# A recommendation tower on one core: two more lookup tables kept on chip, pair products in narrow column tiles, and another way to build masks

## The chip, the core and the metric

One core of one Trainium2 chip runs the whole program. The metric is device time of one execution in microseconds (us); the kernel before takes 456.42 us, the median of three runs (455.27 to 456.6). "PE" is TensorE, "DVE" VectorE, "ACT" ScalarE, "POOL" GpSimd, "SP" SyncE, which issues DMAs here.

## What is computed

For each of 2048 samples, 26 embedding rows of 128 numbers are looked up, one from each of 26 tables, and stacked under the sample's dense row, so that 27 rows of 128 numbers stand there. All 351 scalar products of two different rows (the "pairs") are taken, and dense row, pairs and dense row again go through a three-layer network. All of it is in fp32.

```python
e = jnp.stack([tbl_0[ids[:, 0]], ..., tbl_25[ids[:, 25]]], axis=1)          # 2048 x 26 x 128
combined = jnp.concatenate([dense[:, None, :], e], axis=1)                  # 2048 x 27 x 128
interactions = jnp.einsum('bfd,bgd->bfg', combined, combined)
z = jnp.concatenate([dense, interactions[:, iu, ju]], axis=1)               # iu, ju: upper triangle, 351 pairs
h = jnp.concatenate([z, dense], axis=1)
h = jnp.maximum(h @ W_top1 + b_top1, 0.0)                                   # 607 -> 512
h = jnp.maximum(h @ W_top2 + b_top2, 0.0)                                   # 512 -> 256
y = h @ W_top3                                                              # 256 -> 1
```

The tables have 1000 (seven of them), 1250 (nine), 12500 or 125000 rows.

## The kernel before

The batch is cut into 16 tiles of 128 samples and 8 blocks of two tiles. Two blocks make a turn; the first and the last turn are written out and the two in the middle are a hardware loop (`turns`).

**Gathered tables.** Nineteen tables stay in HBM. For each tile POOL issues 19 indirect DMAs (line 281), each of which fetches 128 rows into a slot of `rows`. There are four slots, one for each tile of a turn, and a slot is refilled when PE has transposed it. That makes 16 x 19 = 304 gathers.

**Kept tables.** The seven tables of 1000 rows (`SMALL`) lie on chip, 125 partitions x 8 chunks of rows, split into a high and a low part (`table_hi`, `table_lo`) whose sum is the fp32 value, so that PE can use its one-pass fp32r form. DVE builds a mask for each chunk (`onehot`, line 525): a comparison of the ids, less the partition's first row, with the number of the chunk. The ids lie in SBUF as fp32 (`ids_f`), 256 samples wide. `select` (line 604) multiplies chunk and mask, 16 matmuls for a table and block, and ACT copies the result into `X` (line 360, `select_out`).

**X.** `X[128 dims, 256 samples, 27 features]` holds a block. `transposes` (line 631) turns the gathered rows of a tile, 20 matmuls with the identity, in groups of one to four features that ACT and DVE copy into `X` (lines 333 and 463).

**Pairs.** `gram` (line 664) multiplies four samples at a time: 4 x 27 = 108 weight columns by 4 x 26 = 104 moving columns. In the 108 x 104 result only the four diagonal blocks are wanted. As fp32 matmuls they run as two passes each, so 512 products stand as 1024 instructions in the trace. `gram_out` copies the diagonal blocks into `grams`, in four nested copies for each bank on ACT and DVE; `unfold` (line 677) turns them on PE, `unfold_group_out` copies the rows into `pairs`, and `pair_transposes` (line 691) turns these once more, so that the 351 pairs lie on partitions.

**Layers.** Layers 1 and 2 (lines 698, 732 and 758) take three fp32r products for each fp32 one, from parts that ACT (high) and DVE (low) make; layer 3 (line 775) is plain fp32. In every block PE's queue has, in this order, the selects of the block mixed with `unfold`, `pair_transposes`, layers 1 and 2 of the block before, then tile 1's transposes, layer 3, and the grams. Each engine works its own queue in order, and semaphores join them.

Of the kernel before, what the change touches and what calls it, by code (L numbers as in the profile page):

```python
# [4 lines left out]
P = 128  # L5
BATCH = 2048
DIM = 128
FEATS = 27
TILE = 128
TILES = 4  # L10
BLOCK = 2 * TILE
PAIR_ROWS = FEATS * (FEATS - 1) // 2
TURNS = BATCH // (TILES * TILE)
HID1, HID2 = 512, 256


SMALL = [2, 6, 7, 13, 16, 18, 24]
LARGE = [f for f in range(FEATS - 1) if f not in SMALL]
SMALL_ROWS = 1000
CHUNKS = 8  # L20
ROWS_P = SMALL_ROWS // CHUNKS
NS, NL = len(SMALL), len(LARGE)
RAW_PARTS = [(0, 112), (112, ROWS_P)]

GROUPS = [(0, 1, 3), (4, 1, 3), (9, 1, 4), (13, 2, 2), (16, 2, 3), (21, 1, 4), (26, 1, 1)]
NG = len(GROUPS)
GROUPS_ACT = range(0, NG, 2)
GROUPS_DVE = range(1, NG, 2)  # L30


PART_GROUPS = [0, 5, 6]
GATHERED = [max(sum(cnt for _, _, cnt in GROUPS[:g]) - 1, 0) for g in PART_GROUPS] + [NL]
PARTS = [b - a for a, b in zip(GATHERED, GATHERED[1:])]

COLS = FEATS - 1
QUADS = BLOCK // 4
QF = 4 * FEATS
QB = 4  # L40
GRAMS = QUADS // (2 * QB)
GRAMS_AHEAD = 3


GRAMS_DVE = [0, 1, 5]
GRAMS_ACT = [0, 2, 3, 4, 6, 7]
LAST_GRAMS_DVE = [0, 1, 3, 5, 7]
LAST_GRAMS_ACT = [0, 2, 4, 6, 7]

UNF = [list(range(f, min(f + 8, COLS))) for f in range(0, COLS, 8)]  # L50
UNF_DVE, UNF_ACT = [2], [0, 1, 3]
LAST_UNF_DVE, LAST_UNF_ACT = [1, 3], [0, 2]

K1 = [(k, min(P, PAIR_ROWS - k)) for k in range(0, PAIR_ROWS, P)]
M1, M2 = HID1 // P, HID2 // P


TR_BANKS = [0, 1, 2, 3]
SEL_BANKS = [2, 3]
GRAM_BANKS = [4, 6, 4, 6, 0, 4, 6, 0]  # L60
UNF_BANKS = [4, 5, 6, 7]
PT_BANKS = [4, 5, 6]
M1_BANKS = [7, 4, 5, 6]
LAST_M1_BANKS = [2, 3, 0, 1]
M2_BANKS = [7, 4]
M3_BANK = 7


def pair_offset(f):
    return f * (FEATS - 1) - f * (f - 1) // 2  # L70


def dlrm_kernel(nc, dense, ids, ids_small, tables, w1, b1, w2, b2, w3, identity, minus_first_row, out):
# [4 lines left out]
    dense_v = dense.rearrange("(r t p) d -> r t p d", t=TILES, p=TILE)  # L78
    ids_v = ids.rearrange("(r t p) f -> r t p f", t=TILES, p=TILE)
    ids_small_v = ids_small.rearrange("f (r h b) -> r h f b", h=2, b=BLOCK)  # L80

    out_v = out.rearrange("(r h b) o -> r h o b", h=2, b=BLOCK)
    NU, NK = len(UNF), len(K1)

    ctx = ExitStack()
    with ctx:  # L86
# [771 lines left out]
```

## Time and profile before

| | |
|---|---|
| median of three runs | 456.42 us |
| the profiled execution | 450.74 us |
| its span from first to last instruction | 448.9 us |
| busy: PE, DVE, ACT, POOL | 372.6, 245.8, 259.6, 320.7 us |
| instructions: PE matmuls, DVE, ACT, POOL | 3048, 754, 596, 308 |
| HBM read | 33.95 MB |
| granted clock of PE, mean over the span | 0.947 |

An engine's busy time is the time in which one of its instructions ran. Matmuls are pipelined, and a row's "mean" is the duration of one from its start to its modelled end. A train of them takes less each than that mean; its cost is read from the start times of the timeline, or as busy time by count.

### The profile page before, as it was taken

How to read it: one execution, taken by the hardware profiler on the slowest of the kernel's cores; microseconds unless marked ns; L12 is line 12 of the kernel's file. 1: busy time of each engine (PE TensorE's matmuls, PEld its weight loads, DVE VectorE, ACT ScalarE, POOL GpSimd, SP SyncE). 2: the span in 40 equal slices, each digit the busy share in tenths (PEclk: the TensorE clock that was granted, in tenths of full speed). 3: DMA queues.
4: the chain of work that ended last, by engine and by line, in shares of the span. 5: the costliest groups of instructions: out<-in, count | busy, mean ns of one | idle time of the engine just before them, and what ended most of it. 6: DMA issues, size and time to landing. Idle time of an engine off the chain costs nothing.

```text
span 448.9 us, 8603 instructions
## 1 busy us (share of the span) xinstructions
PE 372.6 (83%) x3048; PEld 347.0 (77%) x3048; DVE 245.8 (55%) x754; ACT 259.6 (58%) x596; POOL 320.7 (71%) x308
## 2 busy tenths in 40 slices
PE   0053988899999989968999969988799869998868
PEld 0053887898899879956899769976799659996767
DVE  0076658744964487515774556725665247835452
ACT  0333539845884578544784558653694438744572
POOL 5787777677778777877777777877778777777200
PEclk9995989999999999998899969998899988999899
DMA  3898462247212521272216621152212411122000
GB/s 58 195 254 233 89 111 53 56 68 119 68 44 59 118 67 49 50 120 56 60 47 75 114 60 53 41 109 73 61 49 57 115 53 50 47 54 54 23 1 0
DMA packets 24680, 34.37 MB, mean 77 GB/s; under 512 B 8440, under 2 KB 18304, under 8 KB 24650
## 3 DMA queue, kind: packets, MB, share of 16 engines
q1 hardware_dynamic: 14906, 14.03, 17.8%
q0 software_dynamic: 9728, 19.94, 16.7%
q8 instruction: 18, 0.29, 0.3%
q14 instruction: 12, 0.10, 0.1%
q10 hardware_dynamic: 16, 0.01, 0.0%
HBM read 33.95 MB, written 0.01 MB: 76 GB/s over the span
## 4 chain that ended last, share of the span: by engine, by line
POOL 60%; issue 19%; PE 8%; DMA 5%; SPq 4%; ACT 2%; DVE 2%; POOLq 0%
POOL rows L281 60%; DMA rows<-in_tbl 4%; SPq L237 3%; PE ps L664 3%; PE ps L604 3%; PE ps L732 1%; ACT grams L333 1%; ACT pairs L333 1%; PE ps L758 1%; DMA rows<-in_tbl,idx 1%; DVE X L463 0%; DVE grams L463 0%; DVE onehot L525 0%; SPq L221 0%; POOLq L86 0%
## 5 line engine op out<-in xcount | busy, mean ns | idle before, releaser
L281 POOL DMA_INDIRECT rows<-in_tbl,idx x304 | 320.5, 1054 | 97.9 <-issue 94.6
L664 PEld LDWEIGHTS ps<-X 128*108 128x108 f32 x1024 | 109.2, 188 | 11.3 <-issue 4.7
L664 PE MATMUL ps<-X 128*108 128x104 f32 x1024 | 113.1, 273 | 4.6 <-DVE X L463 1.9
L525 DVE TENSOR_SCALAR onehot<-ids_f 125x256 fp32r<-125x256 f32 x448 | 100.3, 297 | 18.8 <-PE ps L604 17.8
L333 ACT COPY grams<-ps 54x208 f32<-54x208 f32 (+6 forms) x188 | 89.4, 494 | 23.0 <-PE ps L664 18.4
L604 PE MATMUL ps<-onehot,table_hi 125*128 125x256 f32 x448 | 67.4, 295 | 35.7 <-DVE onehot L525 35.6
L604 PEld LDWEIGHTS ps<-onehot,table_hi 125*128 125x128 f32 x448 | 59.6, 198 | 36.9 <-issue 34.9
L463 DVE COPY X<-ps 128x384 f32<-128x384 f32 (+2 forms) x48 | 43.2, 931 | 80.3 <-PE ps L631 80.0
L333 ACT COPY X<-ps 128x384 f32<-128x384 f32 x64 | 52.1, 907 | 47.1 <-PE ps L631 47.1
L631 PE MATMUL ps<-ident,rows 128*128 128x128 f32 x320 | 51.3, 296 | 30.4 <-DMA rows<-in_tbl,idx 26.7
L631 PEld LDWEIGHTS ps<-ident,rows 128*128 128x128 f32 x320 | 37.8, 149 | 41.8 <-issue 24.7
L604 PE MATMUL ps<-onehot,table_lo 125*128 125x256 f32 x448 | 64.3, 287 | 0.0
L360 ACT COPY X<-ps 128x256 f32<-128x256 f32 x56 | 37.4, 697 | 45.1 <-PE ps L604 44.9
L463 DVE COPY grams<-ps 108x208 f32<-108x208 f32 (+3 forms) x104 | 46.6, 448 | 29.5 <-PE ps L664 26.1
L604 PEld LDWEIGHTS ps<-onehot,table_lo 125*128 125x128 f32 x448 | 59.4, 197 | 0.0
L333 ACT COPY pairs<-ps 64x104 f32<-64x104 f32 (+8 forms) x142 | 30.7, 216 | 2.6 <-PE ps L677 0.9
L467 DVE TENSOR_TENSOR h_lo<-grams,h_hi 128x256 fp32r<-128x256 f32 x32 | 13.5, 424 | 21.5 <-ACT grams L378 21.2
L698 PE MATMUL ps<-pairs_T_hi,w1p_hi 128*128 128x256 f32 (+1 forms) x84 | 23.8, 283 | 0.0
L698 PE MATMUL ps<-pairs_T_hi,w1p_lo 128*128 128x256 f32 (+1 forms) x84 | 23.8, 283 | 0.0
L698 PE MATMUL ps<-pairs_T_lo,w1p_hi 128*128 128x256 f32 (+1 forms) x84 | 23.8, 283 | 0.0
L376 ACT ACTIVATE h_hi<-ps,b_sb 128x256 fp32r<-128x256 f32 x28 | 13.3, 475 | 17.8 <-PE ps L698 17.8
L467 DVE TENSOR_TENSOR table_lo<-X,table_hi 125x1024 fp32r<-125x1024 f32 x6 | 7.4, 1225 | 26.2 <-ACT table_hi L341 26.2
(61 smaller groups left out, 345.2 us busy)
## 6 DMA issues: line engine op xcount, KB each, us to landing
ids_f<-in_ids_small SPq DMA_DIRECT2D x8, 896.0 KB, 13.5
rows<-in_tbl,idx POOLq DMA_INDIRECT x304, 3.6
X<-in_tbl SPq DMA_DIRECT2D x6, 448.0 KB
rows<-in_dense SPq DMA_DIRECT2D x16, 64.0 KB, 3.1
grams<-in_w SPq DMA_DIRECT2D x2, 256.0 KB, 14.6
rows<-in_w SPq DMA_DIRECT2D x2, 256.0 KB
rows<-in_w SPq DMA_DIRECT2D x1, 512.0 KB, 6.1
rows<-in_tbl SPq DMA_DIRECT2D x1, 448.0 KB
```

The costliest lines, as they stand in the source:

```text
L237: sp.dma_start(raw[n][p0:p1], table[p0:p1]).then_inc(s_raw[n], 16)
L281: nc.gpsimd.indirect_dma_start(out=rows[:, t, 1 + i, :], out_offset=None, in_=tables[f], in_offset=bass.IndirectOffsetOnAxis(ap=idx[:, t, ...
L333: return nc.scalar.copy(dst, src)
L360: nc.scalar.copy(X[:, :, 1 + SMALL[n]], ps[:, SEL_BANKS[(h * NS + n) % 2], 0:BLOCK]).then_inc(s_sel_out, 1)
L376: nc.scalar.activation(h1_hi[:, m, :], ps[:, M1_BANKS[m], 0:BLOCK], ACT.Relu, bias=b1_sb[:, m:m + 1]).then_inc(s_h1_hi, 1)
L463: return nc.vector.tensor_copy(dst, src)
L467: nc.vector.tensor_tensor(lo, x, hi.bitcast(fp32), ALU.subtract).then_inc(landed, 1)
L525: last = nc.vector.tensor_scalar(onehot[0:ROWS_P, i % 2, c, :], ids_f[0:ROWS_P, n, :], float(c), None, ALU.is_equal)
L604: last = nc.tensor.matmul(ps[:, SEL_BANKS[i % 2], 0:BLOCK], part[0:ROWS_P, n, c, :], onehot[0:ROWS_P, i % 2, c, :], start=part is table_hi ...
L631: last = nc.tensor.transpose(ps[:, TR_BANKS[i % 4], j * TILE:(j + 1) * TILE], rows[:, t, slot[f0 + j * step], :], ident[:, :])
L664: last = nc.tensor.matmul(ps[0:QF, GRAM_BANKS[k] + b, j * 4 * COLS:(j + 1) * 4 * COLS], X[:, s0:s0 + 4, :].rearrange("p b s -> p (b s)"), ...
L698: last = nc.tensor.matmul(dst, w, x, start=s, stop=e)
```

## The change

It is a new program for the same result. What differs:

- **Nine tables on chip** (`CHUNKS`): the seven of 1000 rows with 8 chunks of 125 rows, and the tables 1 and 3 of 1250 rows with 10 chunks. That is 76 chunks in place of 56, and 17 gathers for a tile in place of 19. The gathers have three slots in place of four.
- **Masks.** ACT writes the row numbers (ids less the partition's first row) of two tables at a time into a PSUM bank (`row_numbers`), and DVE compares from PSUM (`mask`). The masks go through a ring of 20 chunks. In block 0 ACT makes the last two masks of each table (`last_masks`).
- **Pair products in column tiles.** One product for each sample, 32 weight columns by 26 moving columns; the four samples of a set go to the four 32-partition groups of a PSUM bank. A block has 4 units of 64 samples, each issued in quarters of 16 samples, and between the quarters stand parts of layer 2, transposes or selects.
- **No grams tile, no unfold.** DVE transposes 32 x 32 blocks out of the four PSUM banks straight into `pairs`, one instruction for each of 26 features (`fold`). The instructions overwrite one another's leading columns, so each waits for its neighbour. `pair_transposes` then has 6 matmuls for a block in place of 12.
- **Layer 1's bias** is a row of the weights. DVE makes the low part of h1 from PSUM in one instruction (`h1_rest`), so that ACT writes only the high part.
- The hardware loop is gone; all eight blocks are written out. The output DMA is issued by SP.

```diff
-SMALL = [2, 6, 7, 13, 16, 18, 24]
+CHUNKS = {2: 8, 6: 8, 7: 8, 13: 8, 16: 8, 18: 8, 24: 8, 1: 10, 3: 10}
+SLOTS = 3
+RING = 20
+AHEAD = 4

-        for c in range(CHUNKS):
-            last = nc.vector.tensor_scalar(onehot[0:ROWS_P, i % 2, c, :], ids_f[0:ROWS_P, n, :],
-                                           float(c), None, ALU.is_equal)
+        made = nc.vector.tensor_scalar(onehot[0:ROWS_P, q % RING, :], ps[0:ROWS_P, ID_BANKS[i // 2 % 2], half],
+                                       float(c), None, ALU.is_equal)

-        for j in range(QB):
-            s0 = 4 * (2 * QB * k + QB * b + j)
-            last = nc.tensor.matmul(
-                ps[0:QF, GRAM_BANKS[k] + b, j * 4 * COLS:(j + 1) * 4 * COLS],
-                X[:, s0:s0 + 4, :].rearrange("p b s -> p (b s)"),
-                X[:, s0:s0 + 4, 0:COLS], start=True, stop=True)
+    def gram(n, u, q):
+        for j in range(q * UNIT // 4, (q + 1) * UNIT // 4):
+            for s in range(4):
+                b = (u // 2) * TILE + s * QUADS + (u % 2) * UNIT + j
+                a = PAD + b * FEATS - LEAD
+                last = nc.tensor.matmul(
+                    ps[32 * s:32 * s + 32, GRAM_BANKS[u], j * COLS:(j + 1) * COLS],
+                    X_flat[:, a:a + 32], X[:, b, 0:COLS], start=True, stop=True)

+    def fold(n, i):
+        f = FOLDS[i]
...
+        if f not in (COLS - 1, SPLIT - 1):
+            dve.wait_ge(s_fold, COLS * n + FOLDS.index(f + 1) + 1)
+        src = ps[:, GRAM_BANKS[0]:GRAM_BANKS[-1] + 1, 0:UNIT * COLS].rearrange(
+            "p u (q f) -> p u q f", f=COLS)[:, :, :, f]
+        a = fold_column(f)
+        nc.vector.transpose(pairs[:, :, a:a + 32], src).then_inc(s_fold, 1)

+    def row_numbers(k):
...
+        shifted(ps[0:ROWS_P, bank, :], ids_i[0:ROWS_P, k % ID_BUFS, :], ACT.Identity, c0, 0).then_inc(s_idp, 1)
```

PE's order in a block n from the second on (t = 2n; DVE's is below it):

```diff
+    select(n, 2)
+    select(n, 3)
+    pair_transposes(n - 1)
+    select(n, 4)
+    layer1(n - 1, 0)
+    select(n, 5)
+    layer1(n - 1, 1)
+    select(n, 6)
+    transposes(t, 0)
...
+    layer2(n - 1, 0)
+    for q in range(4):
+        gram(n, 0, q)
+        layer2(n - 1, 1, q, q + 1)
...
+    for i in range(COLS):
+        fold(n - 1, i)
+    masks(n, 4, AHEAD)
+    pairs_T_rest(n - 1)
+    masks(n, 5)
+    masks(n, 6)
+    h1_rest(n - 1, 0, M1_BANKS[0])
```

## Rows read from the trace of the kernel before

**Rows 1.** The page: busy time of each engine, share of the span, instructions.
```profile
PE 372.6 (83%) x3048; PEld 347.0 (77%) x3048; DVE 245.8 (55%) x754; ACT 259.6 (58%) x596; POOL 320.7 (71%) x308
```

**Rows 2.** The page: the chain that ended last, by engine.
```profile
POOL 60%; issue 19%; PE 8%; DMA 5%; SPq 4%; ACT 2%; DVE 2%; POOLq 0%
```

**Rows 3.** Groups of instructions by line: count, then busy us and mean ns.
```profile
L281 POOL DMA_INDIRECT rows<-in_tbl,idx x304 | 320.5, 1054 | 97.9 <-issue 94.6 <-DMA idx<-in_ids 2.9 <-PE ps L631 0.3
L664 PE MATMUL ps<-X 128*108 128x104 f32 x1024 | 113.1, 273 | 4.6 <-DVE X L463 1.9 <-ACT grams L333 1.0 <-DVE grams L463 0.6
L525 DVE TENSOR_SCALAR onehot<-ids_f 125x256 fp32r<-125x256 f32 x448 | 100.3, 297 | 18.8 <-PE ps L604 17.8
```

**Rows 4.** Timeline of POOL: start us, us; two gathers in a row, one long, the last.
```profile
4.78 0.95 POOL L281 DMA_INDIRECT rows<-in_tbl,idx  x1 [0.30 <-issue]
6.03 0.94 POOL L281 DMA_INDIRECT rows<-in_tbl,idx  x1 [0.30 <-issue]
...
280.56 0.94 POOL L281 DMA_INDIRECT rows<-in_tbl,idx  x1 [0.30 <-issue]
281.80 1.96 POOL L281 DMA_INDIRECT rows<-in_tbl,idx  x1 [0.30 <-issue]
...
285.31 3.73 POOL L281 DMA_INDIRECT rows<-in_tbl,idx  x1 [0.30 <-issue]
...
417.88 0.94 POOL L281 DMA_INDIRECT rows<-in_tbl,idx  x1 [0.30 <-issue]
```

**Rows 5.** Timeline of DVE in the same stretch, 280 to 292 us.
```profile
280.49 1.55 DVE L463 COPY pairs<-ps 64x40 f32<-64x40 f32 x8
281.95 1.69 DVE L525 TENSOR_SCALAR onehot<-ids_f 125x256 fp32r<-125x256 f32 x8
284.61 1.08 DVE L467 TENSOR_TENSOR pairs_T_lo<-ps,pairs_T_hi 128x256 fp32r<-128x256 f32 x3 [0.97 <-ACT pairs_T_hi L369]
285.62 3.31 DVE L525 TENSOR_SCALAR onehot<-ids_f 125x256 fp32r<-125x256 f32 x16
```

**Rows 6.** Timeline of PE, 106 to 158 us, at full clock.
```profile
106.66 1.02 PE L775 MATMUL ps<-h,w_sb 128*1 128x256 f32 x4
...
112.55 1.47 PE L631 MATMUL ps<-ident,rows 128*128 128x128 f32 x12
...
115.50 6.62 PE L664 MATMUL ps<-X 128*108 128x104 f32 x64
...
124.95 1.12 PE L604 MATMUL ps<-onehot,table_lo 125*128 125x256 f32 x8
125.91 1.12 PE L604 MATMUL ps<-onehot,table_hi 125*128 125x256 f32 x8
...
132.98 1.04 PE L691 MATMUL ps<-ident,pairs 64*128 64x64 f32 x12
```

**Rows 7.** Windows: us, then busy us (count) of PE, PEld, DVE, ACT, POOL; clock.
```profile
106.00:158.00 52.00, 50.68 (x442) 46.83 (x441) 33.31 (x100) 34.02 (x82) 40.66 (x38) 1.00 0.34 82
```

**Rows 8.** Groups by line, shapes apart, of DVE: busy us, mean ns.
```profile
L463 DVE COPY X<-ps 128x512 f32<-128x512 f32 x16 | 18.7, 1170 | 28.1 <-PE ps L631 28.1
L467 DVE TENSOR_TENSOR table_lo<-X,table_hi 125x1024 fp32r<-125x1024 f32 x6 | 7.4, 1225 | 26.2 <-ACT table_hi L341 26.2
L507 DVE TENSOR_SCALAR grams<-ps,b_sb 128x256 f32<-128x256 f32 x4 | 1.9, 482 | 3.6 <-ACT h_hi L385 3.6
```

**Rows 9.** The same of ACT.
```profile
L360 ACT COPY X<-ps 128x256 f32<-128x256 f32 x56 | 37.4, 697 | 45.1 <-PE ps L604 44.9
L341 ACT CAST table_hi<-X 125x1024 fp32r<-125x1024 f32 x6 | 6.3, 1043 | 9.1 <-DMA X<-in_tbl 9.1
L376 ACT ACTIVATE h_hi<-ps,b_sb 128x256 fp32r<-128x256 f32 x28 | 13.3, 475 | 17.8 <-PE ps L698 17.8
```

**Rows 10.** Timeline of the head and the tail, ACT and PE.
```profile
17.37 1.28 ACT L337 ACT_TABLE_LOAD   x1 [17.37 <-DMA ids_f<-in_ids_small]
...
34.67 1.04 ACT L341 CAST table_hi<-X 125x1024 fp32r<-125x1024 f32 x1 [1.71 <-DMA X<-in_tbl]
36.81 1.04 ACT L341 CAST table_hi<-rows 125x1024 fp32r<-125x1024 f32 x1 [1.09 <-DMA rows<-in_tbl]
...
435.78 1.21 PE L691 MATMUL ps<-ident,pairs 64*128 64x64 f32 x12 [2.04 <-ACT pairs L333]
436.92 2.93 PE L732 MATMUL ps<-pairs_T_hi,w1p_hi 128*128 128x256 f32 x12
```

More of the change, by code:

```diff
@@ L62, with fold_column @@
+TR_BANKS = [[7, 4, 7, 4, 7], [7, 6, 7, 6, 7]]
 PT_BANKS = [4, 5, 6]
 M1_BANKS = [7, 4, 5, 6]
[L64 to L73, printed above, removed]
+M2_BANKS = [5, 6]
+M3_BANK = 2
+LAST_M1_BANKS = [0, 1, 2, 3]
+def fold_column(f):
+    start = PAD + sum(COLS - g for g in range(f)) + (GAP if f >= SPLIT else 0)
+    return start + (COLS - f) - 32
@@ L74, in dlrm_kernel @@
+FOLDS = []
+for i in range(max(SPLIT, COLS - SPLIT)):
+    FOLDS += [f for f in (COLS - 1 - i, SPLIT - 1 - i) if f >= (SPLIT if f == COLS - 1 - i else 0)]
+def dlrm_kernel(nc, dense, ids, ids_kept, tables, w1, b1, w2, b2, w3, identity, shifts, out):
     fp32, f32r, i32 = mybir.dt.float32, mybir.dt.float32r, mybir.dt.int32
@@ L251, in _ @@
[L251 to L267 removed]
+            for k, (_, n, row) in enumerate(K1):
+                sp.dma_start(w1p[0:n, k, :], w1[P + row:P + row + n, :]).then_inc(s_w, 16)
@@ new lines, in masks, with groups_out @@
+            def masks(n, j, c0=0, c1=None):
+                n, j = n + j // NS, j % NS
+                if n < BLOCKS:
+                    for c in range(last_chunk(n * NS + j) + 1)[c0:c1]:
+                        mask(n * NS + j, c)
+            def groups_out(t, *groups):
+                if t % 2 == 0:
+                    dve.wait_ge(s_gram, UNITS * (t // 2))
+                for g in groups:
+                    dve.wait_ge(s_tr, tile_groups(t, g))
+                    group_out(copy, t, g).then_inc(s_tr_dve, 1)
@@ L594, in _ @@
+            for i in range(COLS):
+                fold(BLOCKS - 1, i)
+            pairs_T_rest(BLOCKS - 1)
+            for m in range(M1):
+                h1_rest(BLOCKS - 1, m, LAST_M1_BANKS[m])
         @block.tensor
         def _(pe):
[L596 to L608 removed]
@@ new lines, in wait_moved, with transposes @@
+            def wait_moved(t, g):
+                if g in groups_of_dve(t):
+                    pe.wait_ge(s_tr_dve, moved_dve(t, g))
+                else:
+                    pe.wait_ge(s_tr_act, moved_act(t, g))
+            def transposes(t, g):
+                if g == 0:
+                    pe.wait_ge(s_dense[t % SLOTS], 16 * (t // SLOTS + 1))
+                if t % 2 == 0 and t and g < 2:
+                    pe.wait_ge(s_h1_lo, M1 * (t // 2 - 1) + g + 1)
+                count = sum(1 for col in GROUPS[g] if col)
+                pe.wait_ge(s_rows[t % SLOTS][g], 16 * count * (t // SLOTS + 1))
+                same_bank = [h for h in range(g) if TR_BANKS[t % 2][h] == TR_BANKS[t % 2][g]]
+                if same_bank:
+                    wait_moved(t, same_bank[-1])
+                for j, col in enumerate(GROUPS[g]):
+                    last = nc.tensor.transpose(ps[:, TR_BANKS[t % 2][g], j * TILE:(j + 1) * TILE],
+                                               rows[:, t % SLOTS, GATHERED.index(col), :], ident[:, :])
+                last.then_inc(s_tr, 1)
@@ L845, in columns @@
         return dram(name, _np.asarray(a).reshape(-1, P).T)
+    shifts = -_np.array([[chunks * p + c for chunks, c in SHIFTS] for p in range(P)], _np.float32)
     ids = _np.asarray(inputs["ids"])
```

1125 lines of the change are left out of this document (568 added, 557 removed).

## The prediction

> **What bounds the kernel now.** I read the page's busy shares first. PE is the busiest with 372.6 us, POOL has 320.7 [rows 1]. The chain of work that ended last says otherwise: 60% of it is POOL and 19% "issue" [rows 2], which here is the fixed gap between two gathers. So the gathers set the end. The timeline of POOL shows how. An undisturbed gather takes 0.94 us, and 0.30 us lie before the next, so they start 1.25 us apart [rows 4]. The first one starts at 3.4 us and the last at 417.9 [rows 4], so 303 steps take 414.5 us, 1.37 each. The missing 0.12 us, 36 us in all, is in a few long gathers: one of 3.73 us from 285.31 on, and one of 1.96 from 281.80 [rows 4]. Laid beside DVE's timeline, each covers a train of masks: 16 masks from 285.62 for 3.31 us, 8 masks from 281.95 for 1.69 us [rows 5]. The eight copies out of PSUM just before (from 280.49) [rows 5] have an ordinary gather beside them, 0.94 us from 280.56 on [rows 4]. So a gather stands still while DVE makes masks from SBUF.
>
> The Trainium skill (SBUF — State Buffer, "SBUF: two separate sides") says that a DVE instruction in a two-port mode locks GpSimd out of a shared port pair, so that it can't write descriptors, and that PSUM operands keep DVE out of that mode. By that rule masks from PSUM would leave every gather at 1.25 us; the rows agree as far as they go.
>
> A block is 38 gathers, 52 us. In such a window at full clock PE is already busy for 50.68 us of 52 [rows 7], stretched by small waits: PE is second by little.
>
> **POOL after.** 272 gathers, 34 a block. At 1.25 us a block needs 42.5 us. At the old 1.37 it would be 46.6. The last gather could start at 3.4 + 271 x 1.25 = 342 us.
>
> **PE after.** Costs of one in a train at full clock come from start times [rows 6]. Two trains of 8 fp32r matmuls of 256 columns start 0.96 us apart (124.95 and 125.91): 0.12 each. A transpose of 128 columns is (1.47 - 0.30)/11 = 0.11. A gram pass of 104 columns is (6.62 - 0.27)/63 = 0.10. The 64-column transposes, (1.04 - 0.23)/11, are 0.07. Layer 3 is 1.02 - 0.06 (its successor starts at 107.62) = 0.96 for four. For a block:
> - selects, 76 chunks x 2 x 0.12 = 18.2 us (before: 56 x 2 x 0.12 = 13.4);
> - transposes, 2 x 18 x 0.11 = 3.9 (before 4.4);
> - layers 1 and 2 unchanged, 72 x 0.12 = 8.6; layer 3, 0.9; pair transposes 6 x 0.11 = 0.7, and 13 unfold transposes gone;
> - grams, 256 samples x 2 passes = 512 passes in place of 128.
>
> The price of a narrow pass (32 weight columns, 26 moving) is not in the trace, and everything hangs on it. By columns a quarter of the gram pass is 0.025 us; 26/64 of the 64-column transpose is 0.028, and that one loads 128 weight columns, four times as many. The other end is that a load and a matmul cannot follow each other faster than the fastest train shows, 0.07. Below 0.025 it could come if the four column groups run beside each other; nothing in this trace has that. I take 0.026, near the row of the same kind of product: 13.3 us a block (before 128 x 0.10 = 12.8). So narrow tiles do four times less array work for about the same PE time; what they save is on ACT and DVE. PE's sum is 45.6 us a block, over POOL's 42.5.
>
> **DVE after.** A mask from PSUM reads one element at a time. The nearest rows are pairs_T_lo out of PSUM at the same width, 1.08/3 = 0.36 [rows 5], the mask now at 3.31/16 = 0.21 [rows 5], and 0.48 for a lone tensor_scalar out of PSUM [rows 8]. I take 0.35: 76 x 0.35 = 26.6 us a block (before 56 x 0.21 = 11.8). A fold is 64 elements; the small copies out of PSUM take 1.55/8 = 0.19 for some 26 elements [rows 5], so 0.21, with 0.16 and 0.30 as ends: 26 x 0.21 = 5.5. Groups 4 x 1.17 [rows 8] = 4.7; pairs_T, h1 and dense rests 3 x 0.36 + 4 x 0.42 + 0.4 = 3.2. In all 40 us. DVE loses gram_out and unfold_group_out, which the folds replace.
>
> **ACT after.** Select_out 9 x 0.70 = 6.3; h_hi and h 6 x 0.475 = 2.9 [rows 9]; groups some 6, row numbers 4.5 x 0.65 = 2.9, the rest 2: 20 us a block against 32 now. It is out of question.
>
> **The period of a block.** In PE's queue four waits stay. (a) The folds start when the last gram ends and take 5.5 + 0.3 us; PE has selects 2 and 3 (32 matmuls, 3.8 us, their masks made ahead) meanwhile, so 2.0 are left. (b) Select 4 needs the masks after the folds, 4 x 0.35 = 1.4, against 0.7 of pair transposes: 0.7. (c) Masks 5 come 1.4 + 1.1 + 2.8 = 5.3 us after the folds, when PE is done at 4.4: 0.9. Behind them DVE needs 2.8 to 3.6 us for a table and PE 3.3 to 3.8 for a select and a quarter of layer 1, so the wait doesn't grow. (d) Layer 2 needs the last h1_rest, which stands behind the next block's first masks: 0.5. The sum is 4.1, and a block takes 45.6 + 4.1 = 49.7 us, where it is 52 now.
>
> **The head.** Now ids land at 17.4 us and the last table is cast at 36.8 [rows 10]; the tables come some 2.5 us apart (the casts at 34.67 and 36.81 waited for them). After, the first ids are 250 KB, not 896, so tables start near 9 us, and nine of them are in near 37. But then ACT has for each table in block 0: cast 1.04, select_out 0.70, row numbers 0.33, its two masks some 1.6 (three instructions, one a wait on itself), a group 1.1: 4.7 us, nine times 42. DVE has 1.23 + 6 x 0.35 = 3.3. So selects of block 0 end near 9 + 42 = 51 us, and the first grams start there.
>
> **The sum.** First grams 51; seven periods, 347.9; in the last block grams 13.3, transposes of a tile 1.9, six dense products 0.7: 414.8. Folds 5.8: 420.6. From the first pair transpose to the end of the span it is 448.9 - 435.8 = 13.1 [rows 10], kept as it is, since the layers are the same: 433.7. The execution is 450.74 - 448.9 = 1.8 longer than its span: 435.5 against 450.74. The median of the runs lies 5.7 over the profiled execution; how much of it repeats is open, so I add half: 438.
>
> **Rivals.**
> A, slower: a narrow pass has a floor of its own, set by issuing a load and a matmul and not by columns. For it: 6256 load-and-matmul pairs in place of 3048, and nothing in the trace shows a pair under 0.07 us. Against it: the 64-column row is explained by its columns. 4096 passes; each 0.010 us is 41 us. It decides from 0.026 + 18/4096 = 0.030 us on. At the middle of my ends, 0.045, it gives 438 + 78 = 516; at 0.07 it would be 618. Chance 0.20.
> B, slower: going from full-width matmuls to column tiles and back costs something each time. A block has 12 stretches of quarters between other work, so 24 changes. The bounds are 0 and one whole matmul, 0.27 us [rows 3]: 0 to 6.5 us a block. At 0.1 it is 2.4 a block, 438 + 19 = 457, at the upper end 490. From 0.1 on the change loses. The Trainium skill (TensorEngine Tiling, "Key Properties") states this rule: a change of tiling mode drains TensorE. No row shows one. Chance 0.10.
> C: PE's granted clock falls in stretches of narrow products. At half clock twelve fp32r matmuls take 2.93 us in place of some 1.6 [rows 10]. If a tenth of PE's work ran so, 36 us more, 474. Chance 0.05.
> D, faster: column groups overlap and passes cost 0.015, so that PE falls to 40 us and POOL's 42.5 and DVE's 40 with some waits bound, a period of 45: 438 - 33 = 405. Chance 0.18.
> E: the gathers don't get faster, because something else than the masks held them. Then 46.6 us a block is still under 49.7: no change to the sum, and it is inside the forecast. Under D it would give 417.
>
> Forecast, 420 to 452: chance 0.47.
>
> **How the numbers follow.** 438 is the likeliest. The low end, 400, takes in D; the high end, 500, takes in B, C and the near half of A. Forecast's part under 455 and D make 0.62 faster; 0.06 are within 0.3% (1.4 us), which is about what a measurement can tell here; the far part of the forecast, with A, B and C, makes 0.32 slower.
>
> **What would show each step.** POOL: all gathers after the first block at 1.25 us or waiting for PE's transposes, and the chain no longer on POOL. PE: trains of 32-column passes at 0.026; over 0.030 is A; a gap at each change of width is B; PE clock digits under 9 there are C. DVE: masks 0.35 apart, folds 0.21, some 6 us from last gram to pair transposes. Head: first gram near 51 us. It would be wrong above all by the pass, next by masks: at 0.40 DVE needs 44 us and the waits (b) to (d) grow by 3 us a block, 21 in all.

## The result, and the profile after

The kernel after takes 412.44 us (median of four runs, 408.39 to 416.96); the kernel before, run beside it on the same chip, 455.85 us (454.32 to 456.60). The ratio is 0.8978, with a 95% interval of 0.8927 to 0.9029, so the change makes the kernel about 10% faster. Two of the four runs after (415.1, 416.96) are longer at a lower granted clock and stand outside this comparison; the other two are 409.1 us on average, and later sections set kernels against that figure. The forecast was 438 us, 3.9% faster. The direction was right, and the range of 400 to 500 holds the time, but the size was forecast at under half. The profiled execution took 408.39 us, and its span is 406.6.

The page of the kernel after answers to [rows 1] and [rows 2] with its span, the busy engines, the granted clock in 40 slices, and the chain by engine. Under them stand the groups that answer to [rows 3], and the folds:

```profile
span 406.6 us, 14441 instructions
...
PE 347.1 (85%) x6256; PEld 313.8 (77%) x6256; DVE 300.4 (74%) x908; ACT 179.5 (44%) x298; POOL 263.7 (65%) x276
...
PEclk9965868899999999999999999999999999999978
...
PE 68%; DVE 14%; DMA 6%; ACT 5%; issue 5%; SPq 2%; ACTq 0%
...
L338 POOL DMA_INDIRECT rows<-in_tbl,idx x272 | 263.5, 969 | 84.9 <-issue 80.5
L573 DVE TENSOR_SCALAR onehot<-ps 125x256 fp32r<-125x256 f32 x590 | 201.2, 414 | 9.9 <-ACT ps L350 8.0
...
L713 PE MATMUL ps<-X 128*32 128x26 f32 x4096 | 58.1, 195 | 6.6 <-issue 4.3
...
L607 DVE STREAM_TRANSPOSE pairs<-ps 128x64 f32<-128x64 f32 x208 | 31.4, 221 | 19.1 <-PE ps L713 18.8
```

Three things are to be seen. POOL is gone from the chain, where it had 60% before [rows 2]; PE now has 68%; the forecast had the chain off POOL. The grams are 4096 passes, four times as many as before, and are busy for 58.1 us, about half of the 113.1 of before [rows 3]; the forecast had them about equal (13.3 us a block against 12.8). And the mask costs 414 ns as a mean, where it cost 297 [rows 3].

The windows of two periods after, columns as in [rows 7] (us, then busy us and count of PE, PEld, DVE, ACT, POOL; clock, DMA share, GB/s):

```profile
141.70:185.20 43.50, 41.95 (x784) 37.83 (x783) 36.52 (x115) 19.14 (x32) 32.91 (x35) 1.00 0.33 83
228.20:271.70 43.50, 41.95 (x783) 37.82 (x783) 36.52 (x115) 19.16 (x32) 32.89 (x35) 1.00 0.32 83
```

PE is busy for 41.95 of 43.5 us at full clock, so it leaves 1.5 us idle in a block. The next engine is DVE with 36.5. The grams of the eight blocks start at 68.3, 112.7, 156.0, 199.7, 242.5, 286.2, 330.5 and 373.9 us: seven periods of 43.65, where 49.7 were forecast.

The timeline of PE after, in one block (start us, us), shows a quarter between two selects, and the last stretch, in which five quarters have nothing between them:

```profile
166.30 0.28 PE L677 MATMUL ps<-onehot,table_lo 125*128 125x256 f32 x1
166.51 0.45 PE L713 MATMUL ps<-X 128*32 128x26 f32 x32
166.90 0.38 PE L676 MATMUL ps<-onehot,table_hi 125*128 125x256 f32 x1
167.12 0.28 PE L677 MATMUL ps<-onehot,table_lo 125*128 125x256 f32 x1
...
171.09 2.64 PE L713 MATMUL ps<-X 128*32 128x26 f32 x160
173.67 0.39 PE L676 MATMUL ps<-onehot,table_hi 125*128 125x256 f32 x1
```

In a quarter the pass ends are modelled, so starts are what counts. The starts of its 32 passes lie within 0.263 us, 31 steps of 8.5 ns. From the select before (166.30) to the second one after (167.12) it is 0.82 us. Two steps of 0.12 would be there anyway, so a quarter costs 0.58: 0.27 for the passes (32 x 8.5 ns), 0.31 at its two borders, the change from full-width matmuls to narrow ones and back. The stretch of 160 passes takes 173.67 - 171.09 = 2.58 us, 2.46 of it from its first start to its last: 15 ns a pass, nearly twice as much for each. The starts show why: four pauses of 0.17 to 0.26 us lie in it, 0.94 us together, and the other steps are 10 ns. Eleven quarters and one such stretch, with borders, are 11 x 0.58 + 2.46 + 0.31 = 9.1 us a block, where I forecast 13.3.

The timeline of DVE after, in the same block:

```profile
173.78 3.95 DVE L607 STREAM_TRANSPOSE pairs<-ps 128x64 f32<-128x64 f32 x26 [1.82 <-PE ps L713]
177.65 1.38 DVE L573 TENSOR_SCALAR onehot<-ps 125x256 fp32r<-125x256 f32 x4
...
180.29 5.38 DVE L573 TENSOR_SCALAR onehot<-ps 125x256 fp32r<-125x256 f32 x16
```

A fold costs 3.95/26 = 0.15 us (forecast 0.21), a mask 5.38/16 = 0.34 (forecast 0.35). PE's next selects cover nearly all of the folds.

The head went the other way. The timelines of ACT and then PE after, in the first 70 us, which answer to [rows 10]:

```profile
27.79 1.05 ACT L393 CAST table_hi<-raw 125x1024 fp32r<-125x1024 f32 x1 [6.22 <-DMA raw<-in_tbl]
...
34.43 1.05 ACT L393 CAST table_hi<-raw 125x1024 fp32r<-125x1024 f32 x1 [3.71 <-DMA raw<-in_tbl]
...
58.37 0.87 ACT L350 ACTIVATE ps<-ids_i,shift 125x256 f32<-125x256 int32 x2 [6.90 <-DMA ids_i<-in_ids_kept]
...
68.32 1.82 PE L713 MATMUL ps<-X 128*32 128x26 f32 x128 [0.76 <-ACT X L413]
```

The chain that ended last has the load behind the third of them:

```profile
42.90 15.45 DMA ids_i<-in_ids_kept
```

ACT, which I took to be busy all through the head, waits 6.22, 3.71 and 6.90 us for loads. The ids of the last pair of block 0 are issued at 42.90, behind the weights in SP's queue, and have landed at 58.4. The first grams start at 68.3, where 51 were forecast.

### The profile page after: what moved, and what is told of

It is laid out like the page before. It is cut to its first block, busy times and chain, and to the rows that moved or that the text cites. A ratio compares the mean times of both kernels' runs of the same rounds, so it can differ in the third digit from the quotient of the medians.

```text
span 406.6 us, 14441 instructions
## 1 busy us (share of the span) xinstructions
PE 347.1 (85%) x6256; PEld 313.8 (77%) x6256; DVE 300.4 (74%) x908; ACT 179.5 (44%) x298; POOL 263.7 (65%) x276
## 4 chain that ended last, share of the span: by engine, by line
PE 68%; DVE 14%; DMA 6%; ACT 5%; issue 5%; SPq 2%; ACTq 0%
PE ps L676 16%; PE ps L729 14%; PE ps L677 14%; PE ps L713 12%; PE ps L698 8%; DVE onehot L573 7%; DVE pairs L607 5%; DMA ids_i<-in_ids_kept 4%; DMA raw<-in_tbl 3%; PE ps L763 2%; PE ps L777 1%; ACT ps L350 1%; SPq L282 1%; DVE pairs_T_lo L537 1%; ACT X L346 1%
## 5 line engine op out<-in xcount | busy, mean ns | idle before, releaser
L338 POOL DMA_INDIRECT rows<-in_tbl,idx x272 | 263.5, 969 | 84.9 <-issue 80.5
L573 DVE TENSOR_SCALAR onehot<-ps 125x256 fp32r<-125x256 f32 x590 | 201.2, 414 | 9.9 <-ACT ps L350 8.0
L676 PE MATMUL ps<-onehot,table_hi 125*128 125x256 f32 x608 | 162.5, 302 | 43.3 <-DVE onehot L573 18.7
L676 PEld LDWEIGHTS ps<-onehot,table_hi 125*128 125x128 f32 x608 | 121.0, 199 | 50.9 <-issue 28.3
L677 PE MATMUL ps<-onehot,table_lo 125*128 125x256 f32 x608 | 155.1, 291 | 0.0
L677 PEld LDWEIGHTS ps<-onehot,table_lo 125*128 125x128 f32 x608 | 121.3, 199 | 0.0
L713 PE MATMUL ps<-X 128*32 128x26 f32 x4096 | 58.1, 195 | 6.6 <-issue 4.3
L713 PEld LDWEIGHTS ps<-X 128*32 128x32 f32 x4096 | 45.7, 111 | 23.3 <-issue 14.2
L534 DVE COPY X<-ps 128x512 f32<-128x512 f32 x28 | 33.5, 1195 | 37.5 <-PE ps L698 37.5
L346 ACT COPY X<-ps 128x384 f32<-128x384 f32 (+1 forms) x52 | 54.5, 1056 | 12.7 <-PE ps L698 11.0
L350 ACT ACTIVATE ps<-ids_i,shift 125x512 f32<-125x512 int32 (+1 forms) x44 | 27.0, 628 | 12.8 <-DMA ids_i<-in_ids_kept 12.8
## 6 DMA issues: line engine op xcount, KB each, us to landing
w_raw<-in_w SPq DMA_DIRECT2D x1, 512.0 KB, 13.7
```

What stands on the lines that cost most here:

```text
L338: nc.gpsimd.indirect_dma_start(out=rows[:, t % SLOTS, GATHERED.index(col), :], out_offset=None, in_=tables[col - 1], in_offset=bass.Indire ...
L346: return nc.scalar.copy(dst, src)
L350: return nc.scalar.activation(dst, src, func, bias=shift[0:ROWS_P, at_c:at_c + 1])
L534: return nc.vector.tensor_copy(dst, src)
L573: made = nc.vector.tensor_scalar(onehot[0:ROWS_P, q % RING, :], ps[0:ROWS_P, ID_BANKS[i // 2 % 2], half], float(c), None, ALU.is_equal)
L676: nc.tensor.matmul(selected(j), table_hi[0:ROWS_P, AT[f] + c, :], hot, start=c == 0, stop=False)
```

## Experiments

The kernels below change the kernel after, but for the one that says otherwise. Their ratios are to the kernel before, run beside them. The runs of the kernel before spread by up to 12 us, more than some effects here, so kernels are set against the kernel after by their medians (409.1 us there), by the spans of the profiled executions (406.6), and above all by places in the traces.

**Do the column groups run beside each other?** The theory said yes: four neighbouring products, of two passes each, go to four column groups. The rival was that any pass of 26 columns costs this little. The edit keeps every pass and changes only their order, so that eight passes in a row go to one column group.

```diff
-                for j in range(q * UNIT // 4, (q + 1) * UNIT // 4):
-                    for s in range(4):
+                for s in range(4):
+                    for j in range(q * UNIT // 4, (q + 1) * UNIT // 4):
```

> Within a quarter of 16 samples the order is turned: four samples in a row go to the same 32-column group, then the next group; work and result are the same. In the changed kernel the 32 passes of a quarter start 8.5 ns apart (0.263 us for 31 steps), and 26 fp32 columns at the 0.84 ns a column of the full-width transposes would be 22 ns. Theory 'the four column groups run beside each other': with the same group four times in a row a pass costs near 22 ns, so 0.4 us more a quarter, 6 to 7 us more a block, some 50 us more in all (about 460). Rival 'a narrow pass is simply cheap, 8.5 ns wherever it goes': no change, within 3 us of the changed kernel.

It took 444.04 us (443.4 to 445.45), ratio 0.9764 (0.9689 to 0.984). The timeline of PE, a quarter of 32 passes:

```profile
175.41 0.89 PE L713 MATMUL ps<-X 128*32 128x26 f32 x32
```

The same quarter took 0.45 us before this edit. Passes in it start 22.6 ns apart, against 8.5; all gram stretches together, first to last start, grow from 45.9 to 87.5 us, and a period from 43.65 to 48.6. In five of the seven stretches of 160 passes start 19.9 ns apart, with no pause; so a long stretch is not slow by itself. The granted clock in its periods is 1.00 as well. So the order alone is worth 35 us, both by the spans (441.6 - 406.6) and by the medians, and rival D's mechanism (column groups overlap) is shown; the expectation of some 50 us was too high. A column group and the 32 PSUM partitions behind it can't be told apart by this edit. The price I had forecast, 26 ns, is about that of passes in one column group, 22.6.

The Trainium skill (TensorEngine Tiling (Array Packing), "Key Properties") says that different tiles can load weights and multiply at the same time; the two orders bear it out. It stands in the same list that the prediction cites for rival B. The Trainium skill (TensorE: Matmul & The Clock Gate, "Wait — 56ns, not 53.3ns?") puts a floor of about 25 ns under the distance of two matmuls. That is near the 22.6 ns in one group, which is already under it, while 8.5 ns was measured across four, and here the measurement decides.

**Do the quarters matter?** In a long stretch the passes cost twice as much. The theory said that PE keeps a stock of ready instructions, which matmuls of 0.12 us let it fill and short passes drain. The next kernel issues the same passes in whole units with no work between the quarters.

```diff
                 for q in range(4):
                     gram(n, 0, q)
-                    if n:
-                        layer2(n - 1, 1, q, q + 1)
-                transposes(t + 1, 0)
                 if n:
+                    layer2(n - 1, 1)
+                transposes(t + 1, 0)
...
-                gram(n, 1, 0)
...
-                transposes(t + 1, 2)
-                gram(n, 1, 2)
...
+                for q in range(4):
+                    gram(n, 1, q)
```

> The same grams, but each unit of 64 samples is issued in one stretch, with layer 2, the transposes and the two selects ahead of or behind it and not between the quarters: 2 to 3 stretches a block in place of 13. In the changed kernel stretches of 32 passes run at 8.5 ns a pass and the one stretch of 160 at 12 to 21 ns. Theory 'supply': PE's queue holds some 32 passes that were issued ahead while the 0.12 us matmuls ran; what comes beyond waits for its instructions at 15 to 20 ns. Then 416 passes a block cost 3 to 5 us more and some 10 stretch borders at 0.3 us fall away: 0 to 3 us more a block, 0 to 20 us slower. Rival 'borders cost, passes do not': 3 us less a block, down to where POOL's 42.5 us a block holds: some 8 us faster.

It took 434.99 us (433.28 to 436.36), ratio 0.9542 (0.9466 to 0.9619), so it gives back 26 us (28 by the spans), more than the 0 to 20 that I had expected. The timeline of PE, a stretch of 256 passes in a period of lower clock:

```profile
179.61 2.94 PE L713 MATMUL ps<-X 128*32 128x26 f32 x196
183.91 0.93 PE L713 MATMUL ps<-X 128*32 128x26 f32 x60 [1.36 <-issue]
```

and the windows of two periods, columns as above:

```profile
163.60:212.00 48.40, 42.41 (x785) 39.07 (x785) 36.78 (x115) 18.63 (x32) 33.68 (x36) 0.96 0.29 76
...
256.80:301.90 45.10, 40.81 (x784) 37.50 (x784) 36.75 (x115) 18.73 (x32) 32.35 (x34) 1.00 0.30 78
```

In the middle of the stretch PE stands for 1.36 us with nothing to wait for but "issue". At full clock the period is 45.1 us, 1.5 more than with quarters: seven such periods would be 10 us. The rest came with a clock of 0.96 and less: 47 to 48 us a period. The mean clock of this run is 0.921, that of the kernel after 0.950. In the two periods of 0.96 the granted clock went from 2.4 to 1.2 GHz at 136.4 and at 184.1 us; the second time it is just after the 1.36 us in which PE stood. So the supply theory holds, and a part that it had not priced, rival C's mechanism, comes in where the long stretches are. That the pauses brought the lower clock is likely but not shown: four pauses of over 1 us have no such step behind them.

**What does a pass cost if there are many?** Each quarter is issued twice, the second time over the same place with the same values.

```diff
-                for j in range(q * UNIT // 4, (q + 1) * UNIT // 4):
+                for j in 2 * list(range(q * UNIT // 4, (q + 1) * UNIT // 4)):
```

> Every quarter of narrow products is issued twice in a row (the same result written twice): 64 passes in a stretch in place of 32, 512 more a block. Theory 'PE runs 32 passes that were issued ahead at 8.5 ns and then waits for its instructions at 15 to 20 ns': the second 32 passes of each quarter cost 0.5 to 0.65 us, 8 to 10 us a block, 65 to 85 us more. Rival 'passes cost 8.5 ns however many': 512 x 0.0085 = 4.4 us a block, 35 us more.

It took 526.4 us (523.84 to 527.26), ratio 1.156 (1.147 to 1.1651): 117 us more than the kernel after, and more than the 65 to 85 that I had expected; the rival, 8.5 ns for every pass, would have been 35. The page's group, and two lines of the timeline of PE:

```profile
L713 PE MATMUL ps<-X 128*32 128x26 f32 x8192 | 112.0, 197 | 58.3 <-issue 55.8
```

```profile
152.56 1.86 PE L713 MATMUL ps<-X 128*32 128x26 f32 x128 [2.45 <-issue]
...
184.61 0.78 PE L713 MATMUL ps<-X 128*32 128x26 f32 x64
```

PE idles for 55.8 us in front of gram passes, waiting for "issue", where it idled for 4.3 after. Two windows of this kernel part the two causes:

```profile
184.60:243.60 59.00, 49.08 (x1300) 44.51 (x1302) 37.06 (x116) 18.74 (x32) 32.32 (x34) 0.97 0.22 61
243.60:298.20 54.60, 48.56 (x1294) 43.73 (x1294) 36.70 (x115) 18.49 (x32) 32.08 (x34) 1.00 0.25 70
```

At full clock the period is 54.6 us, 11 more than after, for 512 more passes: 21 ns for each further pass, in place of the 8.5 of the first ones. Eight such blocks would be 88 us; the other periods ran at clocks down to 0.92 and took 58 to 61 us. So for a long series the price of a pass is near the 26 ns of my forecast. The kernel after pays less because it asks for only 512 a block, most of them in portions of 32.

**What limits the supply?** No experiment changed it, but the traces answer a good part of it. Each page has a DMA queue named "instruction"; its lines (packets, MB, share of 16 engines), first after, then with the quarters issued twice:

```profile
q8 instruction: 49, 0.80, 0.8%
```

```profile
q8 instruction: 81, 1.33, 1.0%
```

With the quarters twice the kernel has 22633 instructions against 14441, 8192 more, all of them matmuls and weight loads of PE, and 32 packets of 16 KB more. So a packet carries 256 of PE's instructions, which is 128 passes. Inside the gram stretches, passes start more than 0.8 us apart 3 times after (4.5 us in all), 10 times with whole units (16.4 us) and 36 times with the quarters twice (59.3 us). Every one of these 49 pauses ends 1.24 to 1.54 us after such a packet has landed, whether it began before the packet did or after. The pause of whole units above is one: its packet runs from 181.35 to 182.59 us, and the next pass starts at 183.91. In no trace do two packets start less than 3.29 us apart, and 3.29 us for 128 passes is 26 ns a pass, as the long stretches have it. Read so, PE had run out of fetched instructions in the long pauses. That is read from times that agree, not from an experiment; and the shorter pauses (most of 0.1 to 0.3 us, the first of them some 44 passes into a stretch) are not explained by it.

**Would still shorter stretches gain?** The five quarters that stand together are spread over the two selects that already were there, so that no stretch in the steady blocks is longer than 32 passes, and there are four more of them a block.

```diff
-                if more:
-                    select(n + 1, 0, 0, 2)
-                wait_in_X(t + 1)
-                gram(n, 2, 0)
...
-                for q in range(4):
-                    gram(n, 3, q)
+                for q in range(8):
+                    if more:
+                        select(n + 1, q // 4, q % 4, 4)
...
+                    gram(n, 2 + q // 4, q % 4)
```

> The selects 0 and 1 of the next block are cut into eight pieces in place of four and stand ahead of all eight quarters of units 2 and 3, so no stretch is longer than 32 passes (the changed kernel has one of 160 passes in 2.46 us a block). Theory 'supply with a price for each border': five quarters at 0.263 save 2.46 - 1.32 = 1.1 us a block, four more borders at 0.31 us cost 1.2: no change, within 3 us. Rival 'borders are free, what counts is the supply': 1.1 us a block less, 8 us. Rival 'the period is not PE's': no change either; the passes' own times then still show 0.263 us a quarter.

It took 409.03 us (408.33 to 410.21); its profiled span is 407.1 against 406.6. The timeline of PE:

```profile
210.48 0.45 PE L713 MATMUL ps<-X 128*32 128x26 f32 x32
...
211.53 0.45 PE L713 MATMUL ps<-X 128*32 128x26 f32 x32
```

The gram stretches together shrink from 45.9 to 36.7 us, and nothing of these 9.2 us arrives at the end. The quarters start 1.05 us apart with four matmuls between them (4 x 0.12 = 0.48): 0.57 each, of which 0.31 are borders. The kernel has 120 stretches in place of 92, and 28 x 0.31 = 8.7 us. So the borders cost about what the shorter stretches save, as expected; the unchanged time alone would fit a period that PE doesn't set, but these places in the trace show both sides of it. This is rival B, and it is real: 12 x 0.31 = 3.7 us a block, about 30 us in all. The overlap saves more, (87.5 - 45.9)/8 = 5.2 us a block against one column group.

**Was it right to take the masks from PSUM?** From pair 5 on (the second and third table of block 1) the row numbers are written over the ids in SBUF, and DVE compares from there, as the kernel before did.

```diff
+                if k >= FROM_SBUF:
...
+                        last = shifted(ids_f[0:ROWS_P, k % ID_BUFS, part], ids_i[0:ROWS_P, k % ID_BUFS, part],
+                                       ACT.Identity, c, 0)
...
-        made = nc.vector.tensor_scalar(onehot[0:ROWS_P, q % RING, :], ps[0:ROWS_P, ID_BANKS[i // 2 % 2], half],
+        made = nc.vector.tensor_scalar(onehot[0:ROWS_P, q % RING, :], src,
```

> From pair 5 on ScalarE writes the row numbers over the ids in SBUF and VectorE makes its masks from there, as the kernel before did; the first block stays. Theory 'masks from SBUF hold up the gathers': masks fall from 0.33 to 0.21 us each, gathers stretch from 1.25 to some 1.37 us or more (there are more masks now), 34 a block are 46.6 us and more in place of 43.65: 20 to 40 us slower, and the chain is on POOL. Rival 'the long gathers had another cause': gathers stay at 1.25, VectorE has 9 us a block to spare, and the time is the same or up to 5 us less.

It took 417.16 us (413.61 to 417.92), ratio 0.9144 (0.9062 to 0.9226). The timelines of POOL and of DVE at the same time:

```profile
177.13 5.74 POOL L343 DMA_INDIRECT rows<-in_tbl,idx  x1 [0.30 <-issue]
```

```profile
177.09 3.32 DVE L591 TENSOR_SCALAR onehot<-ids_i 125x256 fp32r<-125x256 f32 x16
...
180.65 2.11 DVE L591 TENSOR_SCALAR onehot<-ids_i 125x256 fp32r<-125x256 f32 x10
```

A mask costs 0.20 us again, and one gather stands for 5.74 us while 26 of them are made. The mean distance of two gathers rises from 1.274 to 1.417 us. The mechanism read from [rows 4, 5] is shown: masks from SBUF hold the gathers, masks from PSUM don't. The Trainium skill (SBUF — State Buffer, "SBUF: two separate sides") gives the shared port pair as its reason, and the gather of 5.74 us agrees with it; that PSUM operands stay out of the two-port mode, which the prediction takes from the same section, is stated by the Trainium skill (VectorE: DVE Perf Modes, "Why PSUM operands drop a tier"). The price is another matter: it cost only 8 us (417.16 - 409.1) to 9 (spans), where 20 to 40 were expected. The windows show why:

```profile
237.30:279.70 42.40, 41.62 (x788) 37.86 (x789) 28.47 (x116) 18.59 (x32) 33.56 (x30) 1.00 0.28 79
279.70:331.30 51.60, 44.89 (x782) 39.70 (x782) 28.16 (x115) 18.74 (x32) 40.63 (x37) 0.90 0.26 73
```

Up to 279.7 a period even takes 42.4 us, less than after, because the masks are cheaper. In the kernel after POOL is 28 us early (its last gather starts 58.7 us before the end, 31 in the kernel before [rows 4, 10]), and this kernel lives on that reserve. Then it is used up: in the last two periods PE waits 6.8 us for gathered rows (four waits of its list of waits); its clock falls to 0.90 in the first of them, which takes 51.6, and the last takes 47.0. By this reading a longer batch would pay the full price; that was not tried.

**Are the gathers still near the bound?** In the kernel after, the three gathers of a tile's last group are left out from the fourth tile on, so POOL has 14 a tile. The result then uses old rows for these tables.

```diff
-                        if col:
+                        if col and not (t >= SLOTS and g == NG - 1):
```

> From the fourth tile on the three gathers of the last group (columns 22 to 24) are left out, so the products use old rows there: 14 gathers a tile in place of 17, 35 us a block in place of 42.5. The rest is the same. Theory 'PE sets the period, and the third slot gives POOL room': within 2 us of the changed kernel (408 to 412). Rival 'POOL still sets it': the period falls by up to 1.2 us to PE's own 42, some 8 us less.

It took 411.76 us (409.9 to 413.62), ratio 0.9064 (0.8995 to 0.9133), with a span of 408.1: no gain, as expected. POOL now stands still, by its list of waits (total us, times, longest):

```profile
POOL rows L338 <- PE ps L699: 45.0, 16, 10.1
```

So the gathers don't set the period after the change.

**What was relieving POOL worth by itself?** This kernel is the one before, and two of its 19 gathers a tile are left out from the second turn on (the result uses old rows there).

```diff
+PARTS[0] -= 2
...
+                        if i < 2 and not first:
+                            continue
```

> The kernel before, with two of its 19 gathers a tile left out from the second turn on (the products use old rows there); nothing else. Kernel before with POOL alone relieved. Theory 'the kernel before is bound by POOL, with PE close behind': POOL's block goes from 52 to 46.6 us, six blocks, 32 us less at most; PE is busy for 50.7 of 52 us but its matmuls need only 41.3 at full clock, so most of it comes: 20 to 32 us less. Rival 'PE's own order binds at once': under 8 us less.

It took 426.74 us (420.98 to 431.98), ratio 0.9418 (0.9327 to 0.9509), 27.5 us less than the kernel before beside it by the medians, 22 to 31 by the interval of the ratio. The page's chain:

```profile
POOL 60%; issue 18%; PE 8%; DMA 5%; SPq 4%; ACT 2%; DVE 2%; POOLq 0%
```

The last gather starts at 390.6 us, where it was 417.9 [rows 4], a window of 150 to 250 us shows PE busy for 96.31 of 100 us, and a block takes about 47 us. So of the change's 42.3 us (450.74 - 408.39), fewer gathers alone can give 22 to 31, though for free here: the new kernel has to pay for them with 20 more chunks of selects and masks a block. From there PE is nearly full, so more needs less work on PE, and the cheaper grams are that. No run parts the rest of the change (folds in place of gram copies and unfold, the bias row, the loop written out).

**What is late next?** The low products of two of the tables are left out from block 1 on, 16 matmuls a block, 1.9 us at 0.12. The result lacks the low part of those rows.

```diff
+                    if n >= 1 and j in (5, 6):
+                        nc.tensor.matmul(selected(j), table_hi[0:ROWS_P, AT[f] + c, :], hot, start=c == 0,
+                                         stop=c == last_c).then_inc(s_used, 1)
+                        continue
```

> From block 1 on the products with the low part of two of the nine kept tables are left out (16 matmuls of 0.12 us, 1.9 us a block; the looked-up rows are less exact). Theory 'PE sets the period': up to 7 x 1.9 = 13 us less, unless the next engine stops it: POOL at 42.5 a block has some 25 us in hand at the end, so little of it is lost; 8 to 13 us less (396 to 402). Rival 'the period is held by POOL or by VectorE's masks': under 3 us less.

It took 404.42 us (403.5 to 405.57), ratio 0.8896 (0.8828 to 0.8963). Median and span fell by 4.7 us, a third of the 13 that 7 x 1.9 would be. The page's chain:

```profile
PE 54%; DVE 23%; DMA 9%; ACT 6%; issue 4%; SPq 3%; ACTq 0%
```

That is between the 8 to 13 of the theory and the under 3 of the rival. DVE's share rises from 14 to 23%. From 112 to 373 us PE's waits for masks grow from 4.8 to 7.8 us by its list of waits, and those for copies, folds and "issue" from 3.3 to 5.2. These 4.9 us are over half of the 8.6 that are missing. So the masks, which PE's work had covered, are the largest part of what is late next, and a saving on PE alone brings 4.7/7 = 0.7 us a block.

**Is the head worth anything?** Three kernels. The first issues the ids of pair 4 ahead of the weights:

```diff
             load_dense(2)
+            more_ids(0, 2)
             sp.wait_ge(s_lo, EARLY_RAWS)
```

> SP loads the ids of pairs 4 and 5 ahead of the layer weights. In the changed kernel they are issued at 42.9 us behind 1.2 MB of weights and land at 58.4, and ScalarE, VectorE and TensorE stand for 7 us in block 0. Theory 'the head is held by that load': first pair products at 61 to 63 us in place of 68.3, total 5 to 8 us less. Rival 'the head is bound by all the bytes that must come in': the weights come later by the same time, the wait moves to them, less than 2 us gained. POOL's stream starts early and does not depend on it, so a gain may also be lost to its 42.5 us a block; then the gain ends at some 5 us.

It took 404.69 us (403.9 to 405.01), ratio 0.8884 (0.8817 to 0.8951). First grams start at 61.6 us, 6.7 earlier, and the next block's at 108.6, only 4.1 earlier. The span is 3.4 us shorter, and the median 4.4, between the 5 to 8 of the theory and the under 2 of the rival. What is late now is again a load of ids, those of a later pair: it is issued at 51.3 us, behind the weights and a dense tile in SP's queue, and ACT waits 2.19 us for it.

The second also moves the row ids of later tiles and the ids of pairs 2 and 3 behind the tables that are used before them:

```diff
-            sp.dma_start(idx[:, 1:, :], ids_v[:, 1:]).then_inc(s_idx, 16)
             load_raw(1)
             load_ids(1)
+            load_raw(2)
+            sp.dma_start(idx[:, 1:, :], ids_v[:, 1:]).then_inc(s_idx, 16)
```

> Ids of pairs 4 and 5 ahead of the weights, as in the run before of that kind, and also the row ids of tiles 1 to 15 behind the third table and the ids of pairs 2 and 3 behind the fourth and sixth table. Theory 'block 0 waits for its tables (the fourth came at 28 us, the fifth at 34.8)': they come 3 to 5 us earlier, first pair products near 58 in place of 61.6, total 3 us less than with the ids alone (about 401). Rival 'from table 5 on ScalarE sets the pace of block 0': under 1 us.

It took 404.91 us (404.07 to 411.72), ratio 0.9059 (0.8953 to 0.9165). First grams start at 57.1 us, 4.5 earlier again, and block 1's at 107.9, 0.7 earlier. So what was gained in block 0 is lost before block 1. The total fits the rival's "under 1 us", but not by its reason, ScalarE's pace: ACT stands and waits for that same load of ids, now issued at 51.24, in its timeline and in the chain that ended last:

```profile
62.59 0.69 ACT L356 ACTIVATE ps<-ids_i,shift 125x512 f32<-125x512 int32 x1 [5.50 <-DMA ids_i<-in_ids_kept]
```

```profile
51.24 11.32 DMA ids_i<-in_ids_kept
```

Behind it in ACT's queue come the casts of the weights and then the copies into `X`, and for the first of these PE waits 5.8 us in block 0. So these two kernels moved the wait from one load of ids to the next, and whether the order could be mended further was not tried.

The third adds masks from SBUF for every second pair, to use up half of POOL's reserve for cheaper masks:

```diff
+def in_sbuf(k):
+    return k >= FROM_SBUF and k % 2 == 1
```

> The new head order, and from pair 5 on every second pair of tables has its row numbers in SBUF, so that half of the masks take 0.20 us in place of 0.33. With all of them in SBUF blocks took 42.2 us in place of 43.6 until the gathers (one each 1.42 us) fell behind. Theory 'VectorE's masks are what PE still waits for, and POOL has 25 us in hand': gathers at 1.34 us end near 367, still ahead of PE; blocks near 42.9, 5 us less than with the head order alone (about 396). Rival 'half of the stalls already make POOL late': the same as or slower than with the head order alone.

It took 404.08 us (400.58 to 404.97), ratio 0.901 (0.892 to 0.9099), where 396 was expected, with 1.307 us between gathers. Block 1's first grams start at 110.6 us, 2.7 later than in the second kernel, and the six periods from there take 43.3 in place of 43.6. With all masks from SBUF a period had taken 42.4, so masks do hold PE a little; why half of them bring less here stays open. The three kernels can't be told apart; each is 3.4 to 4.3 us under the kernel after by its span, and 4 to 5 by the median.

## Why the prediction was right and wrong

By its own sum, in the profiled execution: first grams 51 against 68.3 (+17.3); seven periods 347.9 against 305.6 (-42.3); the last block up to its pair transposes 21.7 against 19.0 (-2.7); the tail 13.1 against 13.7 (+0.6). That is 27.1 less than 433.7, the measured span.

- **The bound before: right.** Gathers set the end, and masks from SBUF held them. Both were shown, by two gathers fewer and by masks from SBUF.
- **The step that failed: "I take 0.026", the price of a narrow pass.** The mechanism "four times less array work for about the same PE time" fell with it. A pass costs 8.5 ns in a quarter, and with borders and the long stretch the grams of a block take 9.1 us, not 13.3. I had taken it from rows in which each matmul uses all columns, so its neighbours can't overlap; for one column group the figure is nearly right (22.6). Nothing in the trace of before could show the overlap, but the diff had the four column offsets in its inner loop. That was a reason to give D more than 0.18. The price did not come whole either: 8.5 ns is what a short portion pays, and the long pauses and the borders are what keeps the grams at 9.1 us a block and not at 512 x 0.0085 = 4.4.
- **Waits of 4.1 us a block: sized too large.** 1.5 us of PE's period are idle. The folds took 0.15, not 0.21, so selects 2 and 3 nearly cover them: the step to the pair transposes is 0.31 us where 0.12 is usual, so (a) was 0.2 in place of 2.0. (b) and (c) were 0.4 each, the two waits on masks below, in place of 0.7 and 0.9. (d) left no wait in this block. The period's miss of 6.05 us is 4.2 from grams and 2.6 from waits, less the 0.6 that PE is busy beyond 45.6 - 4.2.

The timeline of PE after, in the same block as above:

```profile
177.79 0.92 PE L723 MATMUL ps<-ident,pairs 128*123 128x128 f32 x6
...
179.09 0.39 PE L676 MATMUL ps<-onehot,table_hi 125*128 125x256 f32 x1 [0.38 <-DVE onehot L573]
...
183.07 0.38 PE L676 MATMUL ps<-onehot,table_hi 125*128 125x256 f32 x1 [0.40 <-DVE onehot L573]
```

- **Masks 0.35: right** (0.33 to 0.34). **Gathers 1.25: right** (0.94 + 0.30 apart when nothing holds them); their last one starts at 347.9, forecast 342, and 58.7 us lie behind it.
- **The head, 51: wrong by 17.3 us.** "ACT has for each table 4.7 us" took ACT to be the bound and the loads to be in near 37 us. ACT waited 16.8 us for loads in three waits, and one load of ids took 15.45 us behind the weights. I had counted bytes to the tables and not the order in SP's queue. Moving that load brings the first grams 6.7 us forward, of which 3.4 arrive at the end, since a later load of ids is then the late one.
- **Rival A** would have needed passes over 30 ns: not in this kernel, where a pass with its share of pauses and borders costs 9.1/512 = 18 ns, and near 21 to 28 in the longest stretches with twice the passes. **B** is real: 0.31/2 = 0.155 us a change, above the 0.1 from which the change was to lose, but outweighed by D. **C** is absent after (clock 1.00 in the steady periods) and shows where PE waits more. **D** is what happened: a period of 43.65, where its rule was 45, and 409.1 us where it gave 405; the period was shorter still, and the head ate that. **E** did not happen.

The errors have opposite signs, -45.0 and +17.9 us: with a right head the forecast would have been further off.

## What to carry to other kernels

Small products pay if neighbours in the queue go to different column groups, and if they come in short portions between longer matmuls; in long stretches the same passes cost up to three times as much. Count their instructions too: here 128 passes used up a packet of 16 KB, and packets never came closer than 3.29 us. When an engine is relieved, find the next two at once: here PE, and DVE's masks some 0.7 us a block behind it, so that a further saving on PE alone brought a third of its own size. Order the loads of the head by first use, and read in SP's queue what stands ahead of each; after one late load has moved, look for the next.

## What the runs showed of the hardware that was not expected

- Passes of 26 columns in four column groups start 8.5 ns apart; in one group 22.6 ns, at the same clock.
- This rate holds in stretches of 32 (median of 82) and in one of 96. 160 in a row take 12 to 22 ns each, 320 in a row 21 to 28, with pauses inside them.
- All 49 pauses of over 0.8 us inside gram stretches (3 after, 10 with whole units, 36 with the quarters twice) end 1.24 to 1.54 us after a 16 KB packet on the queue "instruction" has landed; 8192 more instructions came with 32 more packets.
- A stretch of narrow products between full-width ones costs 0.31 us for its two borders, beside its passes.
- PE's granted clock fell to between 0.97 and 0.92 in periods with long stretches and to 0.90 in one with waits for gathers, and stood at 1.00 in the steady periods with short ones.
- A single gather stood for 5.74 us beside 26 masks from SBUF.
- DVE turns 64 columns of 32 x 32 blocks out of PSUM in 0.15 us.
